# Weight casts redistributed, two weights cast straight into on-chip memory, and part of Q moved into the first attention slots

**Trace summary.** How to read it: one execution, slowest core, us unless ns; L and a number is a source line. 1 busy time by engine, 2 the same in 40 slices (tenths; PEclk the granted TensorE clock), 3 DMA queues, 4 the chain that set the end, 5 groups by cost and what they waited for, 6 DMA issues and landing times.

```text
span 1356.2 us, 25959 instructions; the slowest of 8 cores (1338.8 to 1356.2 us)
## 1 busy us (share of the span) xinstructions
PE 1298.9 (96%) x8256; PEld 735.2 (54%) x8256; DVE 828.7 (61%) x1460; ACT 571.2 (42%) x1572; POOL 401.4 (30%) x879
## 2 busy tenths in 40 slices
PE   4989999999999999899999999999999999999995
PEld 2577777676776767454444444444444444444442
DVE  6357778787888866574544544545455453226887
ACT  1246666665666655563222222222222222212665
POOL 3014444555555643231110101101010010001776
PEclk9999999999999999999999999999999999999998
DMA  9986878898989967728331222312222112009778
GB/s 198 197 142 110 159 137 151 181 191 188 200 185 196 215 188 259 263 71 289 115 125 47 94 88 84 124 48 94 91 81 94 48 63 78 0 18 354 264 249 247
DMA packets 126085, 200.96 MB, mean 148 GB/s; under 512 B 72672, under 2 KB 78816, under 8 KB 122848
## 3 DMA queue, kind: packets, MB, share of 16 engines
q1 hardware_dynamic: 109536, 172.56, 41.3%
q0 software_dynamic: 16416, 26.74, 15.9%
HBM read 157.34 MB, written 83.89 MB: 178 GB/s over the span
## 4 chain that ended last, share of the span: by engine, by line
PE 78%; DMA 8%; DVE 5%; SPq 3%; POOL 2%; issue 2%; ACT 0%; DVEq 0%; POOLq 0%; ACTq 0%
PE ps_s L434 11%; PE ps_s L446 11%; PE ps_big L446 11%; PE ps_big L434 11%; PE ps_big L321 10%; PE ps_big L309 6%; PE ps_big L347 5%; DMA exr<-xr 3%; PE ps_big L330 3%; PE ps_s L505 3%; PE ps_big L505 2%; PE ps_o L505 2%; SPq L1146 1%; DMA ez<-z_scr 1%; PE ps_o L383 1%
## 5 line engine op out<-in xcount | busy, mean ns | idle before, releaser
L992 POOL TENSOR_SCALAR pn<-p,rl 128x128 bf16<-128x128 f32 x512 | 180.5, 368 | 296.7 <-DVE rl L602 295.7
L877 ACT ACTIVATE p<-ps_s,nm 128x128 f32<-128x128 f32 x512 | 181.8, 368 | 130.1 <-DVE nm L606 126.8
L692 DVE SCALAR_TENSOR_TENSOR ti<-ti,tg 128x512 f32<-128x512 f32 x64 | 44.2, 691 | 141.3 <-ACT tg L928 141.3
L347 PE MATMUL ps_big<-wo,zT 128*128 128x512 bf16 x512 | 123.0, 384 | 3.5 <-DVE kst L596 2.5
L309 PE MATMUL ps_big<-wv,xT 128*128 128x512 bf16 x512 | 124.1, 390 | 1.2 <-DVE zb L588 1.0
L321 PE MATMUL ps_big<-xT,wq 128*128 128x256 bf16 x1024 | 123.5, 276 | 0.2 <-ACT qst L866 0.2
L321 PE MATMUL ps_big<-xT,wk 128*128 128x256 bf16 x1024 | 121.1, 273 | 0.0
L606 DVE TENSOR_REDUCE nm<-ps_s 128x4 f32<-128x512 f32 x128 | 88.3, 690 | 32.7 <-PE ps_s L366 30.0
L321 PEld LDWEIGHTS ps_big<-xT,wq 128*128 128x128 bf16 x1024 | 99.1, 99 | 11.9 <-issue 0.3
L877 ACT ACTIVATION_READ_ACCUMULATOR p<-ps_s,nm 128x1 f32 x512 | 105.1, 205 | 0.0
L321 PEld LDWEIGHTS ps_big<-xT,wk 128*128 128x128 bf16 x1024 | 97.8, 98 | 10.7
(11 more groups left out here) (162 smaller groups left out, 2474.9 us busy)
## 6 DMA issues: line engine op xcount, KB each, us to landing
z_scr<-zb SPq DMA_DIRECT2D x32, 512.0 KB, 8.1
h<-x_scr SPq DMA_DIRECT2D x29, 512.0 KB, 6.1
out<-h SPq DMA_DIRECT2D x28, 512.0 KB, 4.2
xin<-x SPq DMA_DIRECT2D x26, 512.0 KB, 7.1
zb<-z_scr SPq DMA_DIRECT2D x24, 512.0 KB, 4.1
xrb<-xr SPq DMA_DIRECT2D x24, 512.0 KB, 3.5
x_scr<-xrb SPq DMA_DIRECT2D x24, 512.0 KB, 2.9
vst<-v_scr SPq DMA_DIRECT2D x64, 128.0 KB, 7.3
```

The lines of the kernel that those rows point to most:

```text
L347: mm = t.matmul(bank[:], zT[u % 2][:, ft * 128:(ft + 1) * 128], wo[:, ft * D + half * 512:ft * D + half * 512 + 512], start=ft == 0, stop= ...
L877: ex = a.activation(p32[G % 2][:, c], psS[G % 2][:, c], AF.Exp, bias=nm[G % 2][:, pk:pk + 1], accum_out=ls[G % 2][:, pk:pk + 1])
L992: op = g.tensor_scalar(pn[G % 2][:, c], p32[G % 2][:, c], rl[G % 2][:, pk:pk + 1], 1.0, AL.mult, AL.mult)
```

**Timings so far.**

| what | value |
|---|---|
| time, median of 3 runs | 1359.08 us (1356.33 to 1362.25) |
| profiled execution: time | 1357.97 us |
| its span on the slowest core, 7 | 1356.2 us |
| spans of the cores | 1338.8 to 1356.2 us |
| TensorE busy | 1298.9 us, 96% |
| VectorE, ScalarE, GpSimd busy | 61%, 42%, 30% |
| queue of the casting transfers (q0): share of 16 engines | 15.9% of the span |
| its share in the first 100 us (the head's weights) | 65.5% |
| Wq: two casting loads issued | 5.4 and 6.2 us |
| first score matmuls | 89.77 us |
| transposes (8) at 100.62 us, and at 115.05 us | 1.01 us, 0.61 us |
| matmuls of a Q group (16) at 101.42 us, and at 104.58 us | 2.87 us, 1.91 us |
| share of the DMA engines, 1140 to 1200 us | 0.00 |
| share of the DMA engines, 600 to 700 us | 0.47 |

**Task.**

```python
def _L0_attn_ref(x, Wq, Wk, Wv, Wo, bo):
    q = (x @ Wq.T).reshape(N, S, H, hd).transpose(0, 2, 1, 3)   # k, v alike
    att = softmax(einsum('nqhd,nkhd->nhqk', q, k) / sqrt(hd))
    out = einsum('nhqk,nkhd->nqhd', att, v).reshape(N, S, D)
    return out @ Wo.T + bo

def _L0_ffn_ref(x, wf, uf, bf, wi, ui, bi, wc, uc, bc, wo, uo, bo, in_c):
    def step(c, xt):
        ft = sigmoid(xt @ wf.T + c @ uf.T + bf)
        it = sigmoid(xt @ wi.T + c @ ui.T + bi)
        gt = tanh(xt @ wc.T + c @ uc.T + bc)
        return ft * c + it * gt, None
    c_final, _ = lax.scan(step, c0, x)
    return tanh(einsum('tbi,oi->tbo', x, wo) + c_final @ uo.T + bo)

x = x + layernorm(attn(layernorm(x)))
x = x + layernorm(ffn(layernorm(x)))
```

**Patch.** The head makes Q of batch 0 for the first token half only; the second half becomes one more group at the start of each of slots 0 to 3. Casts to the scratch fall from 32 to 24: one in every second slot of the first 32, then one in every eighth slot to slot 89. `wo2` (`fwt[6]`) and the two halves of `uo2` are read as f32 and cast straight into SBUF by transfers that GpSimd issues, at the points where the SyncE queue loaded their bf16 copies.

```diff
 def head_groups():
-            + [("Q", 0, i // 2, i % 2) for i in range(8)])
+            + [("Q", 0, i, 0) for i in range(4)])
 def fills(n, s):
-    out = []
+    out = [("Q", 0, zh, 1)] if n == 0 and q == 0 else []
...
-    fw_scr = dscr("fw_scr", [8, 128, 8192], BF16)
+    fw_scr = dscr("fw_scr", [6, 128, 8192], BF16)
...
-            if G < 96 and G % 3 == 1:
-                precast(G // 3)
+            if G < 32 and G % 2 == 1:
+                precast(G // 2)
+            elif 32 <= G < 96 and G % 8 == 1:
+                precast(12 + G // 8)
+        g.wait_ge(s_big, len(BIG))
+        g.dma_start(out=fwt[6][:].rearrange("p (f m) -> p f m", f=8),
+                    in_=fw_d[6].rearrange("(f p) m -> p f m", p=128)).then_inc(d_fw[6], 16)
         for u in range(8, 32):
             post_r1(u)
             post_r2(u)
+        g.dma_start(out=uo2[0][:].rearrange("p (f m) -> p f m", f=4),
+                    in_=fw_d[7].rearrange("(f p) m -> p f m", p=128)[:, 0:4, :]).then_inc(d_fw[7], 16)
+        g.wait_ge(d_x1[0], 16 * 12)
+        g.wait_ge(d_x1[1], 16 * 12)
+        g.wait_ge(p_ap, 32)
+        g.dma_start(out=uo2[1][:].rearrange("p (f m) -> p f m", f=4),
+                    in_=fw_d[7].rearrange("(f p) m -> p f m", p=128)[:, 4:8, :]).then_inc(d_fw[7], 16)
...
-        s.wait_ge(s_big, len(BIG))
-        fload(6)
...
-        s.wait_ge(d_pre[7], 64)
-        s.dma_start(out=uo2[0][:], in_=fw_scr[7][:, 0:4096]).then_inc(d_fw[7], 16)
-        s.wait_ge(d_x1[0], 16 * 12)
-        s.wait_ge(d_x1[1], 16 * 12)
-        s.wait_ge(p_ap, 32)
-        s.dma_start(out=uo2[1][:], in_=fw_scr[7][:, 4096:8192]).then_inc(d_fw[7], 16)
```

More of the change, by code:

```diff
@@ L263, in build @@
     d_us = [sem(f"d_us{i}") for i in range(3)]
-    d_pre = [sem(f"d_pre{i}") for i in range(8)]
+    d_pre = [sem(f"d_pre{i}") for i in range(6)]
     d_fw = [sem(f"d_fw{i}") for i in range(8)]
```

**Estimate beforehand.** TensorE was taken to set the pace in the head and the 128 attention slots; 5 us from the Q move plus 3 us from the casts made 8 us off 1359, or 1351 us, between 1341 and 1361.

**Effect.** The kernel now needs 0.61% less time.

| | before | after |
|---|---|---|
| time, median of 5 runs | 1359.08 us (1356.2 to 1362.25) | 1350.56 us (1350.08 to 1351.34) |
| ratio | | 0.9939, 95% interval 0.9924 to 0.9954 |
| profiled execution: time; span of the slowest core | 1357.97; 1356.2 us | 1350.08; 1348.4 us |
| spans of the cores | 1338.8 to 1356.2 us | 1337.7 to 1348.4 us |
| mean of the eight spans | 1347.2 us | 1343.1 us |

In the two profiled executions the slowest core gained 7.8 us and the mean core 4.1 us; from fastest to slowest core it was 17.4 us before and 10.7 us after. The profiled execution of the kernel before had a low mean: where both kernels were timed side by side later (7 and 4 runs), the slowest core gained 7.9 us, from 1360.3 to 1352.5 us, and the mean core 6.1 us, from 1351.4 to 1345.3 us. So 2 to 4 us of the gain is that the cores lie closer together.

The account below looks back on a forecast made before the run.

Parts of the forecast that it names:

- 5 us from the head and the first slots: Four Q groups moved from the head into slots 0 to 3 fill 4.0 us of waits; kept clock returns about 1 us.
- 3 us from the casts: Attention slots: 4 us back in slots 32 to 95, 1 us lost in slots 0 to 31.
- Wq's second half "just fits": Head: the second half of Wq lands at about 77 us and is wanted at 77.6 instead of 81 us.
- a lower transfer share: Slots 32 to 95: 8 casts instead of 21 lower the transfer share from 0.88 to about 0.67.
- the 7.0 us of idle time that the forecast also counted: TensorE idles 4.3 us and 7.0 us in the two later stretches, of which 4 us was taken back.
- the rival by which x tiles and V tiles would come late: First 32 slots: five extra casts delay x and V tiles, TensorE waits 2 us per token tile, 1367 us; slower 0.09.
- The forecast's cost of one cast: Casts to the scratch: about 150 us of all queues' time for 32 casts, some 4.4 us each.
- the direct casts ... cost nothing: Direct casts of the last two weights fall where transfers are 0 to 47% busy, at no cost.

**Why the prediction came out right, and which of its terms were off.**

The forecast was 1351 us, between 1341 and 1361; measured were 1350.56 us. That it came within 0.5 us is in part luck. Of its sum, 5 us from the head and the first slots and 3 us from the casts, two terms were off: the head was taken too large (measured 2.7 to 4.3 us), and the direct casts were put at nothing (measured cost 2.0 to 3.4 us). The slowest cores, whose time counts, gained more in slots 32 to 96 than the mean core (7.0 against 3.7 us in the profiles), and that made up for both.

**Main cause of the gain.** Two separate things, each shown by a run. First, TensorE idled 4.0 us in the first four attention slots for want of work, and the Q groups fill that: with the Q move alone the kernel took 0.9971 of the time before (interval 0.9949 to 0.9992). Second, the 21 casts of weights under slots 32 to 95, one in every third slot, made loads late that the work needed. With the Q move and all 32 casts kept, but 16 of them in every fourth of those slots, the kernel took 0.9904 (0.9882 to 0.9926). That placing the casts otherwise gives the gain is shown; whether fewer of them or their regular spacing does it is not separated by a run. The traces speak for the spacing: with 8 and with 16 casts there, the early z tiles (tiles of attention output, read back for their normalisation while the slots run) came equally fast, in 5.4 to 5.5 us (median of 56 loads), and none was issued while a cast was under way; before, it was 33 of 56, and 7.4 us. The whole change took 0.9939, and not 0.990, because its direct cast of `wo2` gives 2.0 to 3.4 us back (mean of the cores, stretch from the last slot to the second recurrence step): with that one transfer issued some 120 us later that stretch is as short as before and the kernel took 0.9900 (0.9869 to 0.9931).

**How a cast hurts.** On core 4 before, GpSimd issues a cast at 287.0 us and the SyncE queue the load of an early z tile at 288.8 us; they land after 12.4 and 13.9 us. VectorE, which works in order, stands:

```profile
302.77 0.69 DVE L622 BATCH_NORM_STATS2 bst<-ez 128x6 f32<-128x512 f32 x1 [7.46 <-DMA ez<-z_scr]
```

It cannot empty the bank of the next group, so TensorE stands too, and what follows runs at the lower clock (eight matmuls in 3.57 us, some 0.45 us each against 0.22 us elsewhere; the granted clock was 0.52 from 304 to 311 us, where 0.5 of full speed is 1.2 GHz):

```profile
305.20 3.57 PE L347 MATMUL ps_big<-wo,zT 128*128 128x512 bf16 x8 [4.68 <-DVE qst L598]
```

How long that load took, the median of eight of each kernel's slowest core in these slots, before (core 7), after (core 3), and with all 32 casts kept but 16 of them in the first 32 slots (core 4):

```profile
ez<-z_scr SPq DMA_DIRECT2D x8, 512.0 KB, 9.6
```
```profile
ez<-z_scr SPq DMA_DIRECT2D x8, 512.0 KB, 5.3
```
```profile
ez<-z_scr SPq DMA_DIRECT2D x8, 512.0 KB, 5.6
```

On the eight cores this median was 6.4 to 10.3 us before, 5.3 to 5.7 us after and 5.4 to 5.7 us in the third kernel.

Which core is hit differs, and why that one is not known: before, the cores needed 259.5 to 271.3 us for slots 32 to 96, four of them 5 to 12 us more than the best; after it 259.3 to 260.6 us, and 259.3 to 267.0 us in a second profile. The time is that of the slowest core, so such waits count in full there: of the 7.8 us between the two slowest cores, 7.0 us lie in these slots. They are not all that sets the cores apart. Slots 96 to 112 took 60.0 to 68.5 us before and 60.1 to 65.7 us after, and a core with 259.6 us in slots 32 to 96 still needed 1351.9 us in all; what differs in slots 96 to 112 was not looked into.

**Head and first slots, forecast 5 us, measured 4.3 us in the mean of the cores (104.2 to 99.9 us at the start of slot 4), 2.7 us in a second profile, 2.9 us with the Q move alone.** The mechanism, moving work into waits and keeping the clock up, was right: the three waits are gone, and so is the clock drop that all eight cores showed at 97 to 102 us (3.4 us long, 6.8 us on one). On core 7 the granted clock of 95 to 104 us went from 0.81 to 1.00. Off was the step that Wq's second half "just fits": on the slowest core it lands at 77.5 us and is wanted at 75.4 us, and seven of eight cores waited 0.3 to 2.7 us. On two of them, which waited 2.3 and 2.7 us, the clock fell there; with the Q move alone it fell on four cores, which waited 3.0 to 5.5 us.

**Casts, forecast 4 us back and 1 us lost.** Slots 32 to 96 gave back 3.7 us in the mean, 1.8 us in a second profile. The reason given, a lower transfer share, is not what the runs show: with 16 casts there at a share of 0.85 TensorE idled as little (0.2 us of 265) as with 8 at 0.71 (0.4 us). And the 7.0 us of idle time that the forecast also counted, from 500 to 600 us, stayed (7.45 us). The loss in the first 32 slots was zero: they take 110.0 us at a transfer share of 0.77 and of 0.96 (150 to 210 us), and between 110 and 210 us VectorE and TensorE wait for no load on the slowest core after. With that the rival fell by which x tiles and V tiles would come late in these slots and the time would be 1367 us. The forecast's cost of one cast was misdivided, without effect on its terms: 150 us over 32 casts are 4.7 us and not 4.4 us each.

**The step that failed: "the direct casts ... cost nothing".** It was argued from the mean share of 0.47 from 600 to 700 us. But within that stretch the share was 0.92 from 631 to 651 us, the plain copy of `wo2` included. And the cast is issued 2.3 us ahead of the xr tile load that VectorE waits for, where the plain copy had stood behind it in the SyncE queue. The xr load took 13.2 instead of 6.8 us, VectorE waited 15.3 instead of 8.4 us, and TensorE then 2.4 us on the slowest core. The cast cost 3.4 us in the mean of the cores (107.3 to 110.7 us from slot 127 to step 2), 2.0 us in a second profile. The direct casts of `uo2`, issued at 1114 and 1116 us on the slowest core, cost nothing: from step 2 to the end all kernels take 634.1 to 634.4 us.

**What stays open.** With the casts changed and the Q move undone, the kernel took 0.9984 (0.9967 to 1.0001), less gain than the two halves of the theory gave. Its trace shows where some of it went: VectorE waited for the first early z tile on five of eight cores, up to 7.0 us on core 7, near 236 us. This load stands right behind the casts in every second of the first 32 slots. The second profile of the changed kernel shows the same on five cores (0.8 to 8.0 us), the one with casts in every fourth slot throughout on none. The load itself took 13.6 to 21.9 us on all cores of the five profiles with casts in every second slot, 7.6 to 8.3 us with casts in every fourth, and 8.4 to 14.1 us before. So an even spread spares this load, but the times (0.9945 and 0.9939) do not tell the two kernels apart, and no run joined the even spread with the later cast of `wo2`.

**What to carry to other kernels.**

Background transfers cost nothing until one load that an in-order engine waits for is late; then they cost the wait, the lower clock behind it, and on eight cores the worst case of all of them. So look less at how many there are, or at the share of a stage (0.85 and 0.96 did no harm here), than at what they meet: list the loads that an in-order engine waits for, and issue the background transfer when none of them is about to start, at a fixed place in their cycle. The mean share of a stage is no warrant for the microseconds in which the transfer runs: ask what else starts with the transfer, and which queue held it back before. And when two stages are brought closer together to fill idle time, look for the load that only just made it before.

**What was not expected of the hardware.**

- Transfer shares of 0.85 and 0.91 over 210 to 475 us, at 187 and 189 GB/s, made 0.2 us and 5.3 us of idle TensorE; the casts stood in every fourth and in every third slot. In the slots before them 0.96 made none.
- A cast transfer of 4 MB of f32 into 2 MB of bf16 on chip took 25.3 us beside other loads and 17.9 us in a quieter stretch; the plain 2 MB load, issued 6 us later in the same stage, took 11.5 us.
- A wait of 2.3 us left the clock up on one core of the changed kernel and brought it down on another, at the same place: 48 matmuls in 5.40 and in 6.98 us. With a wait of 3.7 us (the Q move alone) they took 7.95 us.
